# Fetching some tiles of gathered node rows row by row on the queues of SyncE and ScalarE

**Profiler page.** The page is one execution under the profiler, slowest core; times in us unless marked ns, Lnnn a source line. Parts: engine busy times, 40 slices in busy tenths (PEclk is TensorE's granted clock), DMA queues, the critical chain, the costliest instruction groups (busy, mean ns, idle before and its releaser), DMA issues. The chain is left out here.

```text
span 18105.1 us, 293742 instructions
## 1 busy us (share of the span) xinstructions
PE 13363.7 (74%) x105838; PEld 9699.6 (54%) x105838; DVE 7286.3 (40%) x14618; ACT 6261.3 (35%) x17806; POOL 13289.3 (73%) x14083
## 2 busy tenths in 40 slices
PE   4777788888888888888888888888888333333333
PEld 4666566565565565655566565556566333333333
DVE  2111255554555455545555455545555222211111
ACT  0111245454454454444455445444455100000000
POOL 5777777776777677767777677767777677777777
PEclk9999999998999899989999899989999555555555
DMA  2333222222222222222222222222222111111111
GB/s 73 83 83 82 75 70 71 68 71 64 71 70 70 65 70 70 70 66 69 70 70 71 64 70 70 69 65 69 70 71 70 33 30 30 30 24 17 16 17 16
DMA packets 926392, 1085.22 MB, mean 60 GB/s; under 512 B 457883, under 2 KB 773734, under 8 KB 924966
## 3 DMA queue, kind: packets, MB, share of 16 engines
q1 hardware_dynamic: 452214, 731.96, 12.9%
q0 software_dynamic: 450144, 231.37, 9.6%
q10 hardware_dynamic: 22608, 102.90, 1.4%
HBM read 919.56 MB, written 145.58 MB: 59 GB/s over the span
## 5 line engine op out<-in xcount | busy, mean ns | idle before, releaser
L1075 POOL DMA_INDIRECT xg<-feat,src_idx x12504 | 11811.5, 945 | 4167.5 <-issue 3870.7
L1265 PE MATMUL bank<-xm,ehg 128*128 128x384 f32 x18756 | 7063.1, 537 | 1498.0 <-DVE xm L1106 1496.9
L1106 DVE SCALAR_TENSOR_TENSOR xm<-bank,rank_t,xg 128x384 f32<-128x384 f32 x9378 | 5425.6, 614 | 3134.6 <-DMA xg<-feat,src_idx 1911.3
L1265 PEld LDWEIGHTS bank<-xm,ehg 128*128 128x128 f32 x18756 | 3856.5, 210 | 4232.9 <-issue 1245.6
L1438 ACT ACTIVATE gb<-bank 128x384 f32<-128x384 f32 x9378 | 4602.3, 492 | 3373.7 <-PE bank L1265 3316.4
L1324 PE MATMUL bank<-xg,gb 128*128 128x32 f32 x6252 | 1390.0, 401 | 2529.0 <-DVE xg L1133 1282.7
L1324 PEld LDWEIGHTS bank<-xg,gb 128*128 128x128 f32 x6252 | 1356.9, 331 | 2576.0 <-issue 2218.7
L1075 POOL DMA_INDIRECT gb<-feat,src_idx x1563 | 1475.2, 944 | 563.9 <-issue 475.7
L1283 PE MATMUL bank<-gb,w 128*32 128x120 f32 x60288 | 1744.7, 268 | 7.8 <-ACT tp L1455 7.8
L1413 ACT ACTIVATE cp<-bank 128x32 f32<-128x32 f32 (+1 forms) x471 | 93.5, 198 | 4488.3 <-PE bank L1331 4473.2
L1446 ACT ACTIVATE sx<-bank 32x36 f32<-32x36 f32 (+1 forms) x3768 | 704.3, 187 | 2536.7 <-PE bank L1294 2503.0
(11 more groups left out here) (176 smaller groups left out, 5453.7 us busy)
## 6 DMA issues: line engine op xcount, KB each, us to landing
ehg<-ehid SPq DMA_DIRECT2D x942, 640.0 KB
xg<-feat,src_idx POOLq DMA_INDIRECT x12504
ehid<-ehg ACTq DMA_DIRECT2D x157, 640.0 KB, 3.0
eft<-in_ef_t SPq DMA_DIRECT2D x157, 160.0 KB, 3.1
ehg<-in_ef_e SPq DMA_DIRECT2D x157, 160.0 KB
gb<-feat,src_idx POOLq DMA_INDIRECT x1563
nodesum<-cp SPq DMA_DIRECT2D x1256, 16.0 KB
feat<-hcur SPq DMA_DIRECT2D x200, 62.5 KB
```

Source lines behind the costliest of these rows:

```text
L1075: pool.indirect_dma_start(out=xe[:, g % 4, j, 0:D], out_offset=None, in_=feat_in[:, :], in_offset=bass.IndirectOffsetOnAxis(ap=src_idx[:, ...
L1106: dve.scalar_tensor_tensor(xm[:, t % 4, :].rearrange("p (i w) -> p i w", w=W), ps[7][:, None, 0:W].to_broadcast([128, D, W]), rank_t[:, t: ...
L1265: pe.matmul(ps[t % 3][:, 0:D * W], lhsT=ehg[:, b, KF * j:KF * j + KF], rhs=xm[:, t % 4, :], start=True, stop=True).then_inc(e_pt, 1)
```

**Starting point.**

| what | value |
|---|---|
| time, median of 3 runs | 18109.09 us (18107.48 to 18117.06) |
| profiled execution: its own time | 18106.61 us |
| profiled execution: its span | 18105.1 us |
| TensorE busy | 13363.7 us (74%) |
| GpSimd busy | 13289.3 us (73%) |
| VectorE busy | 7286.3 us (40%) |
| ScalarE busy | 6261.3 us (35%) |
| granted clock of TensorE, mean | 0.838 of full speed |

**Reference program.**

```python
N, E, D = 12500, 200000, 32          # nodes, edges (sorted by dst), features
def segment_sum(src, seg, n): ...
h = relu(layernorm(x))
# layer 0: mean over neighbours
summed = segment_sum(h[src], dst, N); cnt = segment_sum(ones(E), dst, N)
x = x + relu(concat([h, summed / maximum(cnt, 1)]) @ W + b)
# layer 1: edge-conditioned messages and a GRU, six steps
h = relu(layernorm(x)); out = h = relu(h @ lin0_w.T + lin0_b)
w_e = (relu(edge_attr @ en1_w.T + en1_b) @ en2_w.T + en2_b).reshape(-1, D, D)
for _ in range(6):
    msg = einsum('ei,eio->eo', out[src], w_e)
    out = h = gru_cell(relu(segment_sum(msg, dst, N) + conv_bias), h, ...)
x = x + out
# layer 2: sum of relu(node + edge)
h = relu(layernorm(x))
x = x + (1 + eps) * h + segment_sum(relu(h[src] + edge_attr), dst, N)
# layer 3: degree-normalised sum
h = relu(layernorm(x))
x = x + segment_sum(dis[src] * w * dis[dst] * h[src], dst, N)   # and self loops
```

**Modification.** Of the groups 6, 12, ... 150 (25 in a sweep) the last tile is fetched by SyncE, one transfer for each of its 128 rows, and in the sweeps of kinds 0, 2 and 3 the last but one is fetched by ScalarE's queue in the same way. The rows of a tile are spread over six steps, 24 a step (eight in the sixth); each four node numbers are loaded into registers with one load, with a check of their bounds, and four transfers are issued. They land in a buffer of their own, from which VectorE copies them into the group's buffer. GpSimd gathers one or two tiles less in these groups, and the engines that read the rows wait for VectorE's copy as well.

```diff
--- before.py
+++ after.py
@@ -34,6 +34,8 @@
 NCH = 25
 CB = 4
 CN = P * CB
+ROW_PERIOD = 6
+ROWS_A_STEP = 24
 PAD_DST = 1 << 20
 WIN = 128
 EPS = 1e-5
@@ -961,6 +963,13 @@
 
 
 
+        n_row_tiles = (G - 2) // ROW_PERIOD
+        row_idx = sb("row_idx", [n_row_tiles, 2, EDGES], i32)
+        rows_in = sb("rows_in", [EDGES, 2, 4, D])
+        r_ld = [[sem(f"rows_in{q}{k}") for k in range(4)] for q in range(2)]
+        r_cp = [sem(f"rows_copied{q}") for q in range(2)]
+        r_ix = sem("row_indices_in")
+        row_sems = (*r_ld[0], *r_ld[1], *r_cp)
         c_sum = sb("c_sum", [P, 2, CB, D + 2])
         c_agg = sb("c_agg", [P, 2, CB, D])
         c_rz = sb("c_rz", [P, 2, CB, 2 * D])
@@ -976,9 +985,50 @@
         def n_tiles(g):
             return T_REAL - GT * (G - 1) if g == G - 1 else GT
 
-        def gathered(g):
-
-            return 16 * sum(n_tiles(k) for k in range(g % 4, g + 1, 4))
+        def row_tile(g):
+
+            k = g // ROW_PERIOD - 1
+            return k if g % ROW_PERIOD == 0 and 0 <= k < n_row_tiles else None
+
+        def n_row_queues(kind):
+            return 1 if kind == 1 else 2
+
+        def n_gathers(g, kind):
+
+            return n_tiles(g) - (n_row_queues(kind) if row_tile(g) is not None else 0)
+
+        def gathered(g, kind):
+
+            return 16 * sum(n_gathers(k, kind) for k in range(g % 4, g + 1, 4))
+
+        def gather_rows(eng, q, kind, s, feat_in):
+
+            k, part = divmod(s, ROW_PERIOD)
+            first = ROWS_A_STEP * part
+            if q >= n_row_queues(kind) or k >= n_row_tiles or first >= EDGES:
+                return
+            if part == 0:
+                wait(eng, r_cp[q], k - 3)
+            for e in range(first, min(first + ROWS_A_STEP, EDGES), 4):
+                _, nodes = nc.values_load_multi_w_load_instructions(
+                    row_idx[k:k + 1, q, e:e + 4], engines=(eng.engine,), min_val=0, max_val=N - 1)
+                for i in range(4):
+                    eng.dma_start(rows_in[e + i:e + i + 1, q, k % 4, :], feat_in[bass.ds(nodes[i], 1), :]
+                                  ).then_inc(r_ld[q][k % 4], 16)
+
+        def rows_to_group(dve, g, kind, t):
+
+            k = row_tile(g)
+            if k is not None:
+                for q in range(n_row_queues(kind)):
+                    dve.wait_ge(r_ld[q][k % 4], 16 * EDGES * (k // 4 + 1))
+                    dve.tensor_copy(t[:, g % 4, GT - 1 - q, 0:D], rows_in[:, q, k % 4, :]).then_inc(r_cp[q], 1)
+
+        def rows_there(eng, g, kind):
+            k = row_tile(g)
+            if k is not None:
+                for q in range(n_row_queues(kind)):
+                    eng.wait_ge(r_cp[q], k + 1)
 
         def in_chunk(t, c):
             return t[:, CB * c:CB * c + CB, :]
@@ -1040,6 +1090,7 @@
                     for s in range(last_step + 1):
                         if s + 1 < G:
                             features(s + 1, (s + 1) % 2)
+                        gather_rows(sp, 0, kind, s, feat_in)
                         if 0 <= s - lag < G:
                             store(s - lag)
                         c = chunk_at(s, -1)
@@ -1070,13 +1121,13 @@
                 def _(pool):
                     for g in range(G):
                         wait(pool, e_s1, g - 3)
-                        for j in range(n_tiles(g)):
+                        for j in range(n_gathers(g, kind)):
                             t = GT * g + j
                             pool.indirect_dma_start(out=xe[:, g % 4, j, 0:D], out_offset=None, in_=feat_in[:, :],
                                                     in_offset=bass.IndirectOffsetOnAxis(ap=src_idx[:, t:t + 1], axis=0)
                                                     ).then_inc(e_ga[g % 4], 16)
                     for r in range(4):
-                        pool.wait_ge(e_ga[r], gathered(G - 4 + (r - G) % 4))
+                        pool.wait_ge(e_ga[r], gathered(G - 4 + (r - G) % 4, kind))
 
                 @block.vector
                 def _(dve):
@@ -1099,7 +1150,9 @@
                         dve.tensor_tensor(onehot[:, b, :].rearrange("p (j w) -> p j w", w=W),
                                           rank_t[:, GT * g:GT * g + GT, None].to_broadcast([128, GT, W]),
                                           ps[7][:, None, 0:W].to_broadcast([128, GT, W]), ALU.is_equal).then_inc(e_oh, 1)
-                        dve.wait_ge(e_ga[r], gathered(g))
+                        rows_to_group(dve, g, kind, xg)
+                        rows_there(dve, g, kind)
+                        dve.wait_ge(e_ga[r], gathered(g, kind))
                         for j in range(nt):
                             t = GT * g + j
                             wait(dve, e_pt, t - 3)
@@ -1117,6 +1170,7 @@
                     def messages(g):
                         b, r, nt = g % 2, g % 4, n_tiles(g)
                         wait(dve, e_s1, g - 1)
+                        rows_to_group(dve, g, kind, xe)
                         if kind == 0:
                             dve.tensor_copy(xe[:, r, :, D:D + 1].rearrange("p j o -> p (j o)"),
                                             w_t[:, GT * g:GT * g + GT])
@@ -1265,7 +1320,8 @@
                             pe.matmul(ps[t % 3][:, 0:D * W], lhsT=ehg[:, b, KF * j:KF * j + KF], rhs=xm[:, t % 4, :],
                                       start=True, stop=True).then_inc(e_pt, 1)
                         wait(pe, e_sx, g)
-                        pe.wait_ge(e_ga[r], gathered(g))
+                        rows_there(pe, g, kind)
+                        pe.wait_ge(e_ga[r], gathered(g, kind))
                         for j in range(0, nt, 4):
                             k = min(4, GT - j)
                             last = pe.matmul(ps[4][0:D * k, W * j:W * (j + k)],
@@ -1493,6 +1550,7 @@
                                 outer_out(s)
                             if kind == 2:
                                 edges_to_psum(s)
+                        gather_rows(act, 1, kind, s, feat_in)
                         if kind == 1 and 0 <= s - 1 < G:
                             g = s - 1
                             act.wait_ge(e_cq, g + 1)
@@ -1513,7 +1571,7 @@
                     if kind == 0:
                         for b in range(2):
                             act.wait_ge(e_hs[b], 16 * len(range(b, G, 2)))
-            close((*edge_sems, *chunk_sems), e_ga)
+            close((*edge_sems, *chunk_sems, *row_sems), e_ga)
 
         def store_whole(sp, table, n):
             sp.wait_ge(m_st, n)
@@ -1556,6 +1614,13 @@
                                  ).then_inc(m_ra, 16)
                     sp.dma_start(srow[0:G - 128, 1, :], slotnode0[0:1, 128 * SL:G * SL].rearrange("o (g a) -> (o g) a", a=SL)
                                  ).then_inc(m_ra, 16)
+                    with nc.allow_non_contiguous_dma(reason="one transposed index table"):
+                        for q in range(2):
+                            first = GT * ROW_PERIOD + GT - 1 - q
+                            sp.dma_start(row_idx[:, q, :],
+                                         src_t.rearrange("p t -> t p")[first:first + GT * ROW_PERIOD * (n_row_tiles - 1) + 1:
+                                                                       GT * ROW_PERIOD, :]).then_inc(r_ix, 16)
+                    sp.wait_ge(r_ix, 32)
                     sp.wait_ge(e_w1, 2)
                     for j in range(2):
                         sp.dma_start(en1_bd[D * j:D * j + D, KF * j:KF * j + KF], en1[:, :]).then_inc(e_w1, 16)
```

**Predicted.** The prediction took SyncE's in-order row issue as the bound, 16.7 us a step against GpSimd's 12.3 us: 4.2 us in each of 150 steps of nine sweeps, 5.7 ms, for 23,800 us, range 18,300 to 26,500 us.

**Outcome.** Run time went up by 54.4%.

The kernel with the change takes 27,959.8 us (27,956.0 to 27,968.5) against 18,111.6 us before: a ratio of 1.544, interval 1.541 to 1.547, which is 9,848 us more. The profiled execution has a span of 27,966.4 us. It is slower, as forecast, but above the range, which ended at 26,500 us.

The account below looks back on a forecast made before the run.

Parts of the forecast that it names:

- GpSimd sets the pace before, and gathers taken from it are worth 1.25 us each, 0.37 ms in all: GpSimd, all sweeps: gathers run without pause, about 12.4 us a group; 150 + 150 fewer save 0.37 ms, giving 17,735 us alone.
- SyncE goes through the rows in order and becomes the pace of all nine sweeps: SyncE queue: features and stores wait behind the rows, 16.7 us a step against GpSimd's 12.3 us, adding 5.7 ms.
- A packet of four rows takes 2.8 us: SyncE's row issue: one register load, four checks, four times register work and issue; thirty-two packets are 90 us for six steps.
- SyncE's own work is 10 us in six steps: SyncE's own store and load, beside the rows: some 10 us more for six steps.
- the step of 16.7 us: SyncE's step: 90 us of packets and some 10 us of its own work, spread over six steps.
- Part may be cheaper: SyncE's row issue: static one-row issue took 0.28 us, first check may hide load latency; SyncE still above 13 us a step.
- The other way: SyncE stays within GpSimd's step through merged checks and issues under 0.28 us, giving 17,735 us; chance of faster 0.2.
- SyncE sets the pace, so the rows on ScalarE's queue in three sweeps need no term of their own: ScalarE's queue, three sweeps: its added rows were named, but only SyncE's pace was priced, 4.2 us a step in nine sweeps.

**Why it was slower, as forecast, and by more than forecast.**

The main cause: to issue one row at an address from memory, SyncE executes five instructions and a quarter of a load, 0.82 us in all. A tile of 128 rows is 106 us for six steps, beside 13 us of SyncE's own work; GpSimd had needed one gather of 1.25 us for it. That makes 19.8 us a step, where GpSimd had set 12.5 us, and every sweep falls to SyncE's pace: 7.35 us (7.0 to 8.4 us in the three sweeps without recurrence) in each of about 150 steps of nine sweeps is 9.9 ms, against 9,848 us measured. With as many transfers of the same size from fixed addresses, so without loads, checks and register work, the kernel took 17,752.6 us; with the scattered rows and only the checks left out it took 20,634.9 us.

**GpSimd sets the pace before, and gathers taken from it are worth 1.25 us each, 0.37 ms in all: right.** With the rows' issue made cheap by fixed addresses the kernel got 356 us faster than before. In the change itself this gain is not to be had, since GpSimd waits for TensorE anyway, 9 to 11 us after ten gathers in the stretch looked at.

**SyncE goes through the rows in order and becomes the pace of all nine sweeps: right.** Its waits for sums to store fell from 14,024 to 651 us. With half as many tiles fetched row by row, each spread over twice as many steps, so that a step is under GpSimd's 12.4 us, the slowdown vanished (17,987.6 us, ratio 0.993); with a cost for each row it would have been about 22,800 us.

**A packet of four rows takes 2.8 us: the step that failed, by 0.5 us.** It takes 3.30 us. The prediction added the durations of the instructions, as they stood for one store before, with 0.2 us until the load's value is used, and left out what passes between the others. The trace after shows 0.04 us after each instruction, 0.87 us for the 21 of a packet. By terms:

| term of a packet | predicted | measured |
|---|---|---|
| load, until its value is used | 0.47 us | 0.59 us (0.55 us and a gap; 0.34 us for the first packet of the step looked at) |
| four checks | 0.66 us | 1.02 us (from the run without them) |
| four rows: register work and issue | 1.66 us | 1.65 us (issue 0.23 us instead of 0.34 us, and three gaps a row) |
| sum | 2.8 us | 3.26 us (packets are 3.30 us apart) |

The rows' term came out right because two errors cancelled: a single row is issued faster than the store of 128 rows from which the price was taken, and the gaps were missing. The load's term came near by luck. Its 0.2 us of latency joined the median of 149 loads, 0.27 us, to the start times of the first of them, and that one was longer (4708 to 4711 us in the trace before):

```profile
L1036 SPq TENSOR_LOAD <-gbase_i x1: 438/438/438, 4708.9 to 4708.9; - x1
L1036 SPq FUSED_REGOPS  x1: 147/147/147, 4709.4 to 4709.4; - x1
```

The instruction that uses the value followed this load almost at once, so there was no such latency. In the trace after, a load of four registers behind row issues was long by itself, 0.56 us, and one behind a feature load took 0.31 us. What makes a load longer stays open. Thirty-two packets are 106 us instead of 90 us, which is 2.6 us a step.

**SyncE's own work is 10 us in six steps: too small.** Six steps of 19.84 us less 106 us leave 13 us, with the short waits that remain; 0.5 us a step. Of that the store's load is 0.2 us, as it took 0.47 us instead of 0.27 us. The two terms make up the 3.1 us by which the step of 16.7 us was missed, and so the missing 4.2 ms (3.1 us in 150 steps of nine sweeps); since the second is what the first leaves over, their sum closes by itself.

**Part may be cheaper, since a static one-row issue took 0.28 us and the first check may hold some of the load's latency: half right, and it shaped the range.** The issue was cheaper still (0.23 us), but a check costs more than its two instructions, and a load with the gap behind it 0.59 us instead of 0.47 us. The forecast itself is the full sum, without any saving; its range reached 5,500 us below it and only 2,700 us above, so it allowed for savings and hardly for terms left out. The rows of the store before already held the gaps: from the start of its first load, 4708.9 us, to its issue at 4709.8 us were 0.9 us, with 0.67 us of instructions in between (the load's 0.44 us and four short ones).

**The other way, in which the checks of one load merge and rows issue in under 0.28 us: only the second half came.** The trace after has four checks for each load (14,568 to 3,641 from 4200 to 18200 us), and 0.23 us an issue did not bring SyncE under GpSimd's step.

**SyncE sets the pace, so the rows on ScalarE's queue in three sweeps need no term of their own: right, within 71 us.** They cost the same, but hidden. With ScalarE's rows alone the kernel took 20,889.7 us, with SyncE's alone 27,889.0 us, with both 27,959.8 us: in the same sweep the two queues issue side by side, and the slower one counts. "DMA: Bandwidth & Descriptors" of the Trainium skill, section "Rules for kernel authors", says that spreading DMAs over SyncE, ScalarE and GpSimd only saves the time that the sequencers take to issue them. The traces agree on the time of issue: 24 rows took 18.33 us on ScalarE and 18.39 us on SyncE, and ScalarE's beside SyncE's added 71 us in all.

TensorE's mean granted clock fell from 0.838 to 0.739 of full speed, while its busy share fell from 74% to 52%, and its largest matrix product (line 1265 before, 1320 after) went from 537 to 583 ns. That does not set the pace: SyncE, which waits for TensorE's results through ScalarE, waited 651 us in all for sums to store, and with fixed addresses the clock was back at 0.841.

**What to carry to other kernels.**

An engine without a busy share can be full: add up the instructions that it executes in one step, with the gap after each, and compare the sum with the step that binds. Take the pitch from one start to the next in the trace of before rather than the instructions' durations, and do not join a median with the start of one instruction. Work moved to an idle queue is nearly free up to the step and sets the pace beyond it, so a rate just under the step gains (0.993 here) where twice that rate loses half as much again (1.544).

**What the runs showed of the hardware.**

- Between two of SyncE's instructions about 0.04 us pass, and that was a quarter of a packet (0.87 of 3.30 us).
- The time of a register load went with what stood before it. On SyncE a load of four registers took 0.31 us behind a feature load and 0.56 us behind row issues; a load of one took 0.27 us (median) in the kernel before, 0.47 us behind the rows. Why is not shown. The Trainium skill, "DMA: Bandwidth & Descriptors", section "Latency and other measured facts", gives about 600 ns as the floor of such a load; a load of four registers behind row issues comes near it, and the others lie below it, so here the measurement decides.
- A bounds check of one register cost 0.26 us, about as much as the issue of the row that it guards (0.23 us and a gap of 0.04 us).
- The 38,400 transfers of 128 bytes showed no cost beyond 18 us besides their issue: with all of them from fixed addresses, one row after another in the table, the time was 17,752.6 us, 18 us over what the gathers saved would give (18,109.1 - 374).
